# A two-layer transformer block with two mixtures of experts: rows for the second mixture picked by products, constants on other engines, and another order of experts

## The edit

In the last mixture six experts (24 dense steps) come before the slots and two (8 steps) behind them. Only the slots' home addresses go through DRAM. The rows are picked on TensorE: for each slot VectorE makes four 0/1 masks of 128x128, eight products multiply the rows with them, and ScalarE copies the outcome. ROW falls from 264 float16 to 16 int32. GpSimd splits expert 5 before it takes the root for the second half's norm, and waits for the normalised rows before expert 6. In the first mixture the bias of the values is a product with a row of ones, VectorE takes four key masks and ScalarE one less before it copies gates, the values are rounded earlier, and GpSimd splits part of pair 2 before it makes `v1lo`.

```diff
-AFTER = FC
-DENSE = X1 * FC - AFTER
-FETCH = {DENSE - 4: 0, DENSE - 1: 1, DENSE + 3: 2, DENSE + 7: 3}
+AHEAD = 6
+DENSE = AHEAD * FC
+BEHIND = DENSE + SLOTS
+PICK = DENSE - 4
+RING = 8
...
 # GpSimd, first mixture
+            pool.wait_ge(s["kM_last"], 4)
+            split_pair(2, 0, 32, (0,))
             pool.wait_ge(s["v1hi_ready"], 1)
-            pool.wait_ge(s["comb_ready"], G)
             pool.tensor_tensor(v1lo[:], v1[:], v1hi[:], ALU.subtract).then_inc(s["v1lo_ready"], 1)
...
 # GpSimd, last mixture
             pool.wait_ge(s["gate1_ready"], 1)
             split_expert(4)
+            split_expert(5)
             rsqrt(3, 1)
-            for e in range(5, X1):
+            pool.wait_ge(s["xn_ready"], 4 * G)
+            for e in range(6, X1):
                 split_expert(e)
...
                     pool.indirect_dma_start(slots_x, bass.IndirectOffsetOnAxis(place_i[:, t, k:k + 1], 0),
-                                            xrow[:, t, k, :], None).then_inc(s["sent"], 16)
+                                            homes[:, t, k, :], None).then_inc(s["sent"], 16)
...
 # ScalarE, first mixture
+            a.wait_ge(s["v1_copied"], 4)
+            a.activation(v1hi[:], v1[:], ACT.Copy).then_inc(s["v1hi_ready"], 1)
             a.wait_ge(s["kS_ready"], 16 * 16)
-            for h in range(5, 11):
+            for h in range(5, 8):
                 key_mask(h)
...
-            a.wait_ge(s["v1_biased"], 1)
-            a.activation(v1hi[:], v1[:], ACT.Copy).then_inc(s["v1hi_ready"], 1)
-            for h in range(11, H1):
-                key_mask(h)
-            for g in range(G):
-                copy_gates(0, g)
...
             silu_step(0, 0)
+            for h in range(8, 12):
+                key_mask(h)
+            for g in range(G):
+                copy_gates(0, g)
...
 # ScalarE, last mixture
+            def copy_picked(i):
+                a.wait_ge(s["xsTp"], i + 1)
+                a.activation(xsT[:, i, :, :].rearrange("p k c -> p (k c)"), pick_bank(i), ACT.Copy).then_inc(s["xsT_ready"], 1)
...
 # VectorE, first mixture
             ln_apply(1, 1)
-            bias_values()
...
             mul_step(0, 0)
+            for h in range(12, H1):
+                key_mask(h)
             gate_step(0, 0)
...
 # VectorE, last mixture
+            def pick(i):
+                v.wait_ge(s["where_ready"], 1)
+                v.wait_ge(s["xsTp"], reached(i - RING + 1))
+                for t in range(TG):
+                    last = v.tensor_scalar(picked[:, i % RING, t, :], slot_no[:], where[:, t, i:i + 1], None, ALU.is_equal)
+                last.then_inc(s["picked_ready"], 1)
...
-                if n in FETCH:
-                    copy_slots(FETCH[n])
+                if PICK <= n < PICK + SLOTS - 2:
+                    pick(n - PICK + 2)
+                if n == STEPS - 3:
+                    v.wait_ge(s["in_first"], 16)
+                    route(add_slots(1))
+                if n == STEPS - 2:
+                    v.wait_ge(s["in_last"], 16)
+                    add_slots(0).then_inc(s["summed"], 1)
             add_expert(X1 - 1)
-            for t in range(TG):
-                v.wait_ge(in_back[t], 16)
-                add_slots(0, t).then_inc(s["summed"], 1)
...
 # TensorE, values of layer 1
+                    for q, c_ in whole if b < NB - 1 else [(slice(0, S), slice(b * S, (b + 1) * S)), (slice(S, P), slice(0, S))]:
+                        mm(o[q, :], ones_row[:, q], pc("bv"), start=True, stop=False)
+                        last = mm(o[q, :], ctxT[:, c_], wq[:, 2, :], start=False, stop=True)
...
-            keep_warm(3, 6)
+            keep_warm(3, 4)
+            router(1, 0, 0, X0, "gate_w")
             transpose_norm(1, 1, 4)
-            for g in range(G):
-                router(1, 0, g, X0, "gate_w")
+            router(1, 0, 1, X0, "gate_w")
...
-            keep_warm(4, 10)
+            keep_warm(4, 4)
...
 # TensorE, last mixture
-            def transpose_slots(b):
-
-                pe.wait_ge(in_slots[b], 16)
-                pe.wait_ge(s["xsT_ready"], b)
-                for i, n in enumerate(batch(b)):
-                    for k in range(2):
-                        c = (2 * i + k) * S
-                        last = pe.transpose(bank(5)[:, c:c + S].bitcast(F16), xslot[:, n, k * P:(k + 1) * P], idh[:])
+            def pick_rows(i):
+
+                pe.wait_ge(s["rows_ready"], 1)
+                pe.wait_ge(s["picked_ready"], i + 1)
+                pe.wait_ge(s["xsT_ready"], reached(i - 1))
+                for k in range(2):
+                    for t in range(TG):
+                        last = mm(pick_bank(i)[:, k * P:(k + 1) * P], xrow[:, t, k, :], picked[:, i % RING, t, :],
+                                  start=(t == 0), stop=(t == TG - 1))
                 last.then_inc(s["xsTp"], 1)
...
+                if PICK <= n < PICK + SLOTS:
+                    pick_rows(n - PICK)
-                if DENSE <= n < DENSE + SLOTS:
+                if DENSE <= n < BEHIND:
                     slot_down(n - DENSE, owner[n - DENSE])
```

More of the change, by code:

```diff
@@ L232, in build_program @@
         yback = kept_m[:, _a + _b + _c:_a + _b + _c + 16 * E].bitcast(F32).rearrange("p (k t c) -> p k t c", k=2, t=TG)
-        xslot = kS[:].rearrange("p j c -> p (j c)")[:, 0:SLOTS * ROW].rearrange("p (n c) -> p n c", n=SLOTS)
+        picked = kS[:].rearrange("p j (a t c) -> p (j a) t c", t=TG, c=P)
+        homes = sb("homes", [P, TG, 2, ROW], I32)
+        slot_home = sb("slot_home", [P, SLOTS, ROW], I32)
+        slot_no = sb("slot_no", [P, P], F16)
+        starts = sb("starts", [P, 16])
+        inside = sb("inside", [P, 2, TG * 2 * 16])
+        where = sb("where", [P, TG, 16])
         sorted_ = combt[:].rearrange("p g t c -> p (g t c)").bitcast(F32)[:, 0:256]
@@ L322, in projected, with part, turn, pick_bank @@
             return bank(b)[:, c:c + P]
-        def batch(b):
-            return range(max(4 * b - 1, 0), 4 * b + 3)
+        def part(n):
+            m = n if n < DENSE else n - SLOTS
+            return m // FC, m % FC
+        def turn(e):
+            return e if e < AHEAD else SLOTS + e
+        def pick_bank(i):
+            return bank((5, 7)[i % 2])[:, 0:2 * P]
         def rank_at():
@@ L383, in _ @@
             sp.wait_ge(s["sent"], 16 * 2 * TG)
[L384 to L389, removed]
+            sp.dma_start(slot_home[:], slots_x.rearrange("(n p) c -> p n c", p=P)).then_inc(s["in_homes"], 16)
             sp.wait_ge(s["y_sent"], 16 * (SLOTS - 1))
@@ L392, in _ @@
             sp.wait_ge(s["y_last"], 16)
-            for t in (0, 2):
-                sp.dma_start(yback[:, 0, t, :], back_v[:, 0, t, :]).then_inc(in_back[t], 16)
+            sp.dma_start(yback[:, 0, :, :], back_v[:, 0, :, :]).then_inc(s["in_last"], 16)
+            sp.wait_ge(s["summed"], 1)
+            sp.dma_start(out_v[:, gt(1), :], xr[:, gt(1), :]).then_inc(s["out_done"], 16)
             sp.wait_ge(s["yacc"], X1)
             sp.dma_start(out_v[:, gt(0), :], xr[:, gt(0), :]).then_inc(s["out_done"], 16)
-            for t in range(TG):
-                sp.wait_ge(s["summed"], t + 1)
-                sp.dma_start(out_v[:, TG + t, :], xr[:, TG + t, :]).then_inc(s["out_done"], 16)
-            sp.wait_ge(s["out_done"], 16 * (1 + TG))
+            sp.wait_ge(s["out_done"], 16 * 2)
         @block.gpsimd
@@ L442, in _, with split_pair @@
             pool.wait_ge(s["klo_ready"], 1)
-            def split_pair(j, p, arrivals):
-                for q in range(2):
+            def split_pair(j, p, arrivals, parts=(0, 1)):
+                for q in parts:
                     c = slice(0, 2 * P) if q == 0 else slice(2 * P, 3 * P)
@@ L484, in _ @@
             pool.iota(tile_no[:], [[1, 16]], base=0, channel_multiplier=0, allow_small_or_imprecise_dtypes=True)
-            below = rt[:, 0].rearrange("p i t x -> p (i t x)")[:, 0:P]
+            below = rt[:, 0].rearrange("p g t x -> p (g t x)")
             fill(pool.iota(below, [[1, P]], base=0, channel_multiplier=-1, allow_small_or_imprecise_dtypes=True))
+            pool.iota(starts[:], [[P, 16]], base=0, channel_multiplier=0, allow_small_or_imprecise_dtypes=True)
+            counts = inside[:, 0, 0:P]
+            fill(pool.iota(counts, [[1, P]], base=1, channel_multiplier=0, allow_small_or_imprecise_dtypes=True))
+            pool.tensor_scalar(slot_no[:], counts, 1.0, 1.0, ALU.mult, ALU.mult)
+            pool.iota(homes[:], [[P, TG], [N, 2], [0, ROW]], base=0, channel_multiplier=1)
+            pool.iota(slot_home[:], [[P, SLOTS], [0, ROW]], base=2 * N, channel_multiplier=1).then_inc(s["spare_ready"], 1)
             pool.memset(ones_x[:], 1.0)
@@ L766, in _ @@
                     a.wait_ge(s["s1"], NT)
-                    a.activation(xrow[:, :, :, 0:P], xn[:, gt(1), :].unsqueeze(2).to_broadcast([P, TG, 2, P]), ACT.Copy, scale=XS)\
-                        .then_inc(s["rows_hi"], 1)
```

(97 more changed lines are left out.)

104 lines of the change are left out of this document (44 added, 60 removed).

## The computation

```python
def reference(x, ctx, ...):                 # x: 1024 tokens x 128, ctx: 16 x 64 x 128, all float32
    x = x + mlstm(layernorm(x), ctx, ctx)   # layer 0: 4 heads, gated, causal
    x = x + moe0(layernorm(x))              # 16 experts, top 4 of sigmoid scores, and a shared expert
    x = x + attention(layernorm(x), ctx)    # layer 1: 16 heads of 8, biases on q, k, v, out
    x = x + moe1(layernorm(x))
    return x

def moe1(xf, router_w, w1, w2):             # 8 experts, 128 -> 512 -> 128
    top_vals, top_idx = lax.top_k(xf @ router_w.T, 2)
    gate = softmax(top_vals)
    comb = zeros((N, 8)).at[arange(N)[:, None], top_idx].add(gate)
    for e in range(8):
        h = gelu(xf @ w1[e].T)
        out = out + comb[:, e:e + 1] * (h @ w2[e].T)
```

## The kernel as it stood

| | before |
|---|---|
| median of 3 runs | 258.52 us (256.69 to 264.0) |
| profiled execution | 254.94 us, its span 252.0 us, mean granted clock 0.929 |
| TensorE matmul busy | 208.1 us (83%), 1984 products |
| VectorE busy | 192.7 us (76%), 509 instructions |
| ScalarE busy | 145.0 us (58%), 244 instructions |
| GpSimd busy | 137.9 us (55%), 174 instructions |
| chain that ended last | PE 43%, DVE 24%, issue 9%, DMA 8%, ACT 8%, POOL 6% |

### Profiler output for the unedited kernel

The page is one execution under the profiler, slowest core; times in us unless marked ns, Lnnn a source line. Parts: engine busy times, 40 slices in busy tenths (PEclk is TensorE's granted clock), DMA queues, the critical chain, the costliest instruction groups (busy, mean ns, idle before and its releaser), DMA issues.

```text
span 252.0 us, 5823 instructions
## 1 busy us (share of the span) xinstructions
PE 208.1 (83%) x1984; PEld 140.3 (56%) x1984; DVE 192.7 (76%) x509; ACT 145.0 (58%) x244; POOL 137.9 (55%) x174
## 2 busy tenths in 40 slices
PE   8979893798799999676695668999885988999970
PEld 3426691363355555344474565677563767888760
DVE  6674638795888888878969999799979766776655
ACT  2142248969555544446677886687594475656640
POOL 8638970263578787738535347007997740245540
PEclk9999998868999999999569797999999799999995
DMA  6920243001012110652200000000220125001133
GB/s 228 394 107 3 56 99 130 0 1 31 1 34 64 34 31 0 187 140 83 83 3 0 3 4 1 4 0 3 85 86 0 46 62 145 12 33 46 34 96 112
DMA packets 12889, 15.63 MB, mean 62 GB/s; under 512 B 1744, under 2 KB 9808, under 8 KB 12736
## 3 DMA queue, kind: packets, MB, share of 16 engines
q1 hardware_dynamic: 10736, 12.77, 16.5%
q0 software_dynamic: 736, 1.53, 1.8%
q10 hardware_dynamic: 1392, 1.00, 1.2%
HBM read 11.18 MB, written 3.06 MB: 57 GB/s over the span
## 4 chain that ended last, share of the span: by engine, by line
PE 43%; DVE 24%; issue 9%; DMA 8%; ACT 8%; POOL 6%; SPq 1%; DVEq 0%; POOLq 0%; ACTq 0%
DMA attention_or_experts<-ctx_v 4%; PE ps L1643 3%; POOL slots_x L553 3%; PE ps L1430 3%; PE ps L1428 3%; PE ps L1429 3%; DVE xn L804 2%; DVE attention_or_experts L1003 2%; DVE keys_or_scores L1012 2%; PE ps L1628 2%; POOL rstd L409 2%; ACT kM L630 2%; DVE rmax L998 2%; PE ps L1515 2%; PE ps L1343 2%
## 5 line engine op out<-in xcount | busy, mean ns | idle before, releaser
L743 ACT ACTIVATE ps<-ps 128x512 f32<-128x512 f32 x47 | 27.4, 584 | 26.1 <-PE ps L1562 16.4
L1191 DVE SCALAR_TENSOR_TENSOR attention_or_experts<-ps,attention_or_experts 128x512 f16<-128x512 f32 x47 | 31.8, 683 | 6.8 <-ACT attention_or_experts L748 6.4
L1281 PE MATMUL ps<-idle 128*128 128x512 f16 x90 | 24.3, 424 | 6.7 <-ACT v L620 3.8
L748 ACT ACTIVATE attention_or_experts<-ps 128x512 f16<-128x512 f32 x47 | 27.8, 593 | 0.0
L558 POOL DMA_INDIRECT slots_y<-kM,kS x15 | 14.4, 957 | 23.5 <-DVE kM L1214 22.5
L530 POOL TENSOR_TENSOR attention_or_experts<-attention_or_experts 128x1024 f16<-128x1024 f32 x8 | 17.0, 2129 | 17.6 <-ACT attention_or_experts L707 17.6
L1578 PE MATMUL ps<-keys_or_scores,attention_or_experts 128*128 128x128 f16 x128 | 23.8, 223 | 3.4 <-issue 2.2
L1580 PE MATMUL ps<-keys_or_scores,attention_or_experts 128*128 128x128 f16 x128 | 23.9, 224 | 0.0
L1579 PE MATMUL ps<-keys_or_scores,attention_or_experts 128*128 128x128 f16 x128 | 23.9, 223 | 0.0
L658 ACT ACTIVATE attention_or_experts<-ps 128x512 f32<-128x512 f32 x18 | 10.6, 595 | 17.4 <-PE ps L1430 17.4
L1281 PEld LDWEIGHTS ps<-idle 128*128 128x128 f16 x90 | 9.5, 110 | 19.3 <-issue 5.0
(11 more groups left out here) (253 smaller groups left out, 688.4 us busy)
## 6 DMA issues: line engine op xcount, KB each, us to landing
raw<-w_second SPq DMA_DIRECT2D x5, 512.0 KB, 3.5
raw<-w_first SPq DMA_DIRECT2D x9, 192.0 KB, 2.3
raw<-w_second SPq DMA_DIRECT2D x6, 256.0 KB, 3.0
attention_or_experts<-ctx_v SPq DMA_DIRECT2D x1, 1056.0 KB, 9.3
slots_x<-kS SPq DMA_DIRECT2D x1, 990.0 KB, 6.5
kS<-slots_x SPq DMA_DIRECT2D x3, 264.0 KB, 3.4
rw<-rows ACTq DMA_DIRECT2D x1, 512.0 KB, 6.7
ctxT<-ctx_t SPq DMA_DIRECT2D x1, 512.0 KB, 6.7
```

The lines of the kernel that those rows point to most:

```text
L743: a.activation(up_bank(n), up_bank(n), ACT.Gelu, scale=1 / (XS * XS)).then_inc(s["gelu"], 1)
L748: a.activation(ehi[:, n % 4, :], up_bank(n), ACT.Copy, scale=HS).then_inc(s["hhi1"], 1)
L1191: v.scalar_tensor_tensor(elo[:, n % 4, :], up_bank(n), HS, ehi[:, n % 4, :], ALU.mult, ALU.subtract)\
L1281: mm(bank(b), idle[:, 0:P], idle[:], start=True, stop=True)
```

## A guess before measuring

The prediction took ScalarE to bound the start, GpSimd's late root the last layer's normalising, and TensorE's own chain the sorted steps; -2.6 + 2.2 + 5.1 - 1.0 - 3.5 = +0.2 us gave 258.5 us, range 252 to 265.

## Measured

Run time went up by 3.4%.

The changed kernel takes 263.84 us (median of 10 runs, 260.85 to 271.01), the kernel before 257.6 us in the runs beside it (252.98 to 264.63). The ratio is 1.034, 95% interval 1.026 to 1.042: slower. The profiled execution of the changed kernel took 263.99 us with a mean granted clock of 0.930, the one of the kernel before 254.94 us with 0.929. Both are read stretch by stretch, with the clock of the stretch beside it where it matters.

A forecast was written before the change was run, and what follows sets the result against it.

The forecast's parts named there:

- the first mixture's constants: Before the first experts, ScalarE sets the pace; earlier rounding, four masks left and no VectorE bias: 2.6 us saved.
- GpSimd's order: Last layer: expert 5 split before the second half's reciprocal root, normalised rows start later: about 2.2 us lost.
- the row picks on TensorE (less the transposes): Sorted steps: picks for 15 slots cost 6.8 us, less 1.7 us for 30 transposes: 5.1 us added.
- the gather through DRAM that goes: Sorted steps: scatter and reading back of rows leave the path, some 1 us saved by estimate.
- the end: After the slots: eight dense steps hide the results' return, only one expert's sum and the store stay: 3.5 us saved.
- eight products that pick a slot's rows cost about 0.45 us, 6.8 us for 15 slots: Sorted steps: TensorE's own chain of waits; picks priced from eight small transposes that took 0.45 us.
- The rival that the forecast named: Sorted steps: picks fill TensorE's idle time and cost nothing, 253 us, over 2% faster; chance 0.25.

## Afterwards

### Why the prediction was wrong

The forecast was no real change, 258.5 us within 252 to 265, by the sum -2.6 + 2.2 + 5.1 - 1.0 - 3.5. The terms stood for the first mixture's constants, GpSimd's order, the row picks on TensorE (less the transposes), the gather through DRAM that goes, and the end. The changed kernel is 3.4% slower than the kernel before, some 8.6 us by the ratio. The median of 263.84 us lies inside 252 to 265, but only because the range was wide: no change was forecast, and the kernel is clearly slower.

Steps are counted in the last mixture, 0 to 46, by the start of VectorE's low part (what the rounding to float16 leaves over). In each step TensorE makes first products for a later step, ScalarE applies gelu and rounds, VectorE takes the low part, and TensorE makes the second products. In the changed kernel TensorE also picks a slot's rows by eight products, and ScalarE copies them.

**Main cause: the place of the row picks in the step.** Once slots are picked on TensorE, the stretch of the last mixture from its step 20 to its step 43 takes 46.01 us instead of 38.82, 7.2 us more at full clock. With the same picks issued ahead of the step's first products instead of behind them, and nothing else changed, it took 40.10 us, so 5.9 of the 7.2 us hang on their place. With the picks behind, the step is a turn of three engines (L751 copies a pick, L741 is the gelu, L746 the rounding). ScalarE of the changed kernel:

```profile
221.13 0.38 ACT L751 ACTIVATE kM<-ps 128x256 f16<-128x256 f32 x1 [1.04 <-PE ps L1635]
221.41 0.59 ACT L741 ACTIVATE ps<-ps 128x512 f32<-128x512 f32 x1
221.92 0.59 ACT L746 ACTIVATE attention_or_experts<-ps 128x512 f16<-128x512 f32 x1
```

VectorE's low part behind it:

```profile
222.55 0.69 DVE L1209 SCALAR_TENSOR_TENSOR attention_or_experts<-ps,attention_or_experts 128x512 f16<-128x512 f32 x1 [0.74 <-ACT attention_or_experts L746]
```

and TensorE's second products (L1667), first products (L1653, one line of three, once for each quarter of the expert's weights) and next-but-one pick (L1635) behind that:

```profile
223.38 0.28 PE L1667 MATMUL ps<-keys_or_scores,attention_or_experts 128*128 x1
...
224.07 0.22 PE L1653 MATMUL ps<-kM,keys_or_scores 128*128 128x128 f16 x1
224.30 0.23 PE L1653 MATMUL ps<-kM,keys_or_scores 128*128 128x128 f16 x1
224.55 0.23 PE L1653 MATMUL ps<-kM,keys_or_scores 128*128 128x128 f16 x1
224.82 0.23 PE L1653 MATMUL ps<-kM,keys_or_scores 128*128 128x128 f16 x1
225.07 0.61 PE L1635 MATMUL ps<-kS,kM 128*128 128x128 f16 x8
```

ScalarE idles 1.04 us until the pick that it copies is done, and the gelu (L741) and rounding (L746) queued behind the copy wait with it. From that copy at 221.13 to the copy of the pick of 225.07 (at 225.72), two steps later, 4.6 us pass: copy and two ScalarE passes 1.4, low part 0.7, second products 0.7, first products 1.0, pick 0.5, and the hand-overs. That is 2.3 us a step, where the dense steps of the kernel before were 1.31 us apart and its slot steps 1.7 to 1.8. It stretches the four dense steps that carry a pick as well as the slot steps.

That the turn does hold the step is seen at the second products: the low part ends at 223.24 us and they start at 223.38. In all 11 slot steps that also pick they start 0.14 to 0.17 us behind the end of the low part. In the kernel before it had been done for 0.7 to 1.9 us; there the low part of a step and its second products are

```profile
218.85 0.68 DVE L1191 SCALAR_TENSOR_TENSOR attention_or_experts<-ps,attention_or_experts 128x512 f16<-128x512 f32 x1
...
221.40 0.28 PE L1643 MATMUL ps<-keys_or_scores,attention_or_experts 128*128 x1
```

The turn stands only some 0.14 us a step above TensorE's own pace, though; what stays open of that is said below.

The Trainium skill's page "TensorE: Matmul & The Clock Gate", section "Architectural detail: the array is 16× 32×32, not 1× 128×128", says that ScalarE and VectorE are strict first-in-first-out queues. The trace agrees: the gelu of 221.41 us needed nothing of the pick and did not overtake the copy that waited 1.04 us.

**The failed step: "eight products that pick a slot's rows cost about 0.45 us, 6.8 us for 15 slots".** It priced the picks at their own duration, as if TensorE were full because the chain rests on it, and put the waits that they bring at nothing. Eight such products without dependants in each slot step of the kernel before cost 1.6 us over the stretch, 2.2 with the three steps behind it, not 6.8. And with one picking product for a slot instead of eight the changed kernel's stretch still took 43.16 us, 4.3 of the 7.2 us. Their own time is thus neither what had to be paid in the kernel before nor the bulk of what was paid here. The net of +4.1 us for picks, transposes and the gather measured +7.2; the 1.0 us put down for the gather was not tried by itself. The rival that the forecast named, picks in TensorE's idle time at no cost, comes near with the picks first: 1.3 us over the kernel before in this stretch.

**The end: -3.5 was mis-sized, -1.3 came.** The forecast took 236.74 us for the last result row of the kernel before; it is the last on the chain, the last of all 15 started at 240.66. It gave dense steps 1.8 us; the last ones of the kernel before are 1.31 us apart. The eight steps behind the slots do hide the return of results: from the last low part to the end it is 5.5 us instead of 8.9, near the forecast's 3.5 less. But the steps 43 to 46 ahead of it take 5.3 us instead of 3.2. The first of their intervals (1.91 us instead of 1.31) holds the sum of the seventh expert, the other two (1.76 and 1.66 us) the two sums of returned rows, 1.1 us each, ahead of VectorE's low parts. With those two sums behind the last low part the end was 0.9 us shorter.

**GpSimd's order: right, and of the right size.** The split of expert 5's weights ahead of the reciprocal root for the second half's norm was forecast to cost 2.2 us. Steps 0 to 10 took 19.96 us instead of 17.73, and 17.73 again with the root put first.

**The first mixture: right where it acts.** A gain of 2.6 us was forecast, and 2.7 us were there at the first rounding and at the third norm. How much of it reaches the last mixture goes with the clock. The changed kernel's profiled execution (mean granted clock 0.930) reached step 0 at 164.91 us. Five others of kernels that are the same up to there reached it at 160.17 and 162.58 us with 0.952 and 0.944, and at 164.94, 170.19 and 170.63 us with 0.926, 0.922 and 0.893. The kernel before reached it at 163.38 us, and with only later products added at 162.52. By the two early ones of the changed order against these two, 1.6 us of the gain are left; that is few executions for such a difference.

**A stretch that the forecast left out.** Steps 10 to 20 took 19.88 us before and 20.19 in the changed kernel's profiled execution, but 21.4 us in three of the four others that are the same there. What lengthens it is not shown. With 0.3 to 1.5 us for it, the measured terms -1.6, +2.2, +7.2 and -1.3 come to 6.8 to 8.0 us, near the 8.6 us of the ratio.

**What stays open.** In the changed kernel the turn (2.3 us a step) stands only just above TensorE's own sum of first products, picks and second products (1.0 + 0.5 + 0.7 us), and putting the picks first shortened both, since the first products then ran 0.17 instead of 0.25 us apart. No run divides the 5.9 us between the two. An estimate from the starts on TensorE: in the 11 steps it waits for the low part for 0.14 us a step more than it needs between products, and the closer spacing saves four times 0.08 us a step; so the smaller part would be the wait and the larger the spacing. That the turn alone holds the step when TensorE has room is shown with one picking product: 2.1 us a step, the second products 0.14 us behind the low part in all 11 steps, and 0.3 to 0.7 us behind the start of the pick ahead of them. Issuing ScalarE's copy a step later gained only 1.7 us, as a shorter turn of pick, copy and first products then held the step at 2.2 us.

### What to carry to other kernels

An engine on which the chain rests need not be full: before work added to it is priced at its own duration, look whether its instructions are as closely spaced as elsewhere in the same trace, or have gaps. A helper operation in a pipelined step is placed by what queues behind it: if an in-order engine must wait for something produced late in the same step, everything behind it waits too, and the step becomes the sum of the turn (the loop of work and waits that leads back to the same operation) divided by the steps it spans. Write that turn down before the first run, and again for each place to which the operation could be moved, since moving it one step can close another.

### What the runs showed of the hardware

The first products of a slot take their weights at an address from a register and come in groups of three for a quarter of the expert. From group to group they mostly started 0.25 us apart in the changed kernel (37 of 45 at 0.24 us or more) and always when ScalarE copied the picked rows one step later; in the kernel before in about half of the cases. They started 0.17 us apart, hence 0.056 us a product, when eight products with fixed addresses stood right ahead of them (the picks put first, 41 of 45; the transposes of the kernel before), and also when eight that nothing waits for were added to each slot step of the kernel before (44 of 47). The Trainium skill's page "TensorE: Matmul & The Clock Gate", section "Wait — 56ns, not 53.3ns?", gives 55.6 ns between warm products of 128 columns, which the closer spacing matches. What makes the wider spacing was not tried by itself.

Eight added products of 128 columns (0.45 us) in a step that the chain laid wholly on TensorE lengthened that step by 0.11 to 0.14 us on average (1.6 us by step 43, 2.2 by step 46, for 15 steps).
